# A two-layer step with hand-written engine orders: a column sum carried in 16 bits, and the orders of all engines written anew

## Chip, cores and metric

One core of a Trainium2 chip runs the kernel. The metric is the device time in microseconds (us) of one launch; the table of times shows the median of three runs.

## The reference

Four sequences of 1024 tokens, 512 wide, go through attention and a gated MLP, each followed by a residual addition and a layer norm:

```python
q = (x @ Wq)                      # 16 heads of 32; k and v have one head of 32
q, k = rope(q), rope(k)           # first 16 dims of each head
scores = q k^T * hd ** -0.5, causal, window of 128 keys
attn = softmax(scores);  out = (attn @ v) @ Wo + bo
x = layernorm(x + out)
gate = silu((x @ fp8(gate_w)) * gate_scale);  up = (x @ fp8(up_w)) * up_scale
x = layernorm(x + ((gate * up) @ fp8(down_w)) * down_scale)   # inner width 1536
```

The weights of the MLP are rounded to fp8 values inside the kernel.

## The kernel before

The 4096 tokens are 16 groups of 256 (`GROUPS`), each of two tiles of 128. For each group the same steps are done, and every step has a name, `NAME.args:group`. Most products are made from a high and a low part of one operand, so that a step on one engine is followed by a split on others. The steps that matter here, in the order of the data:

- `XT.half` transposes x on TensorE; ScalarE and VectorE split it. `KV` and `Q.a` are the products with the key/value and query weights. `KX` (L620) transposes keys and values back, VectorE's `KV` (L927 to L937) adds the halves and rotates the keys, ScalarE's `KH` (L795) and VectorE's `KH` (L955) split them.
- ScalarE's `KV` (L782) takes the absolute values of V and, with `accum_out`, their sum for each partition (`v_sum`, float32). TensorE's `KT` multiplies that sum, broadcast to 128 columns, with the two columns `v_weigh` (L641), then transposes the split keys (L644). Both land in `bank_a`. ScalarE's `KT` copies the keys to `k_stack` (L811). VectorE's `VB` takes the exponent of the sum (L942) and derives a scale for V from it; `VH` and `VL` split V by that scale.
- The rotated queries go to DRAM and back by DMA (`QP`, `QS` on the sync queue) into `q_stack`. `S.a.r` (L658) makes the scores of four heads; ScalarE (L821) and VectorE (L979, L982) merge the two key blocks under the mask and take the maximum. `E` is the exponential, `R` the reciprocal of the sums (L987), `N` on GpSimd (L1123) the normalisation, `PT` the transposition (L671) with its split (L834, L992), `PM` the masked copy (L999), `PV`/`PW` the products with V (L699), `O2`/`O3` their split, `WO` the output product (L569 to L571).
- `XB` on GpSimd (L1102) adds the bias to the residual that `LR` has loaded; `LN1`, `LNS`, `LN2` are the first layer norm; `X1T` transposes its result.
- For each of 12 blocks of the inner width: `G.i` and `U.i` (L733, L734), `A1`, `A2`, `B` on ScalarE, VectorE and GpSimd, and `DN.i` (L747). GpSimd's `B` is L1132. `Y`, `YA`, `YS`, `YN` and the store `ST` end the group.
- Only at the start: `C.k` loads one of 36 blocks of MLP weights, `WE` (L881), `WA` (L890) on VectorE and two `W` steps on ScalarE and GpSimd round it; `SW` splits the attention weights. `Z.n` is eight idle transposes into `down` on TensorE.

The order of the steps on each engine is written out by hand in strings. `FIRST` has the steps up to the end of iteration 2; `ORDER` is one iteration, in which `NAME:age` is the step of the group that is `age` behind; it is run, unrolled, for every n from `RAMP` = 3 to the end, and a step whose group does not exist is left out. So at the end the same order runs with gaps in it. All steps wait for each other by semaphores alone. In `ORDER`, TensorE's `KT:1` stands between `PV.1:2` and `PW.1:2`.

Of the kernel before, what the change touches and what calls it, by code (L numbers as in the profile page):

```python
# [36 lines left out]
P = 128  # L37
# [64 lines left out]
        S.0.1:1 E.0.0:1 A1.0:0 S.0.2:1 E.0.1:1 A1.1:0 S.0.3:1 W.24:0 B.0:0 PT.0.0:1 S.1.0:1 XT.0:2 A1.2:0 E.0.2:1
        S.1.1:1 W.25:0 PT.0.1:1 B.1:0 A1.3:0 XT.1:2 S.1.2:1 E.0.3:1 A1.4:0 S.1.3:1 PT.0.2:1 E.1.0:1 W.26:0 W.27:0
        B.2:0 KE:2 W.28:0 E.1.1:1 PT.0.3:1 B.3:0 QH.1:2 W.29:0 A1.5:0 E.1.2:1 E.1.3:1 QH.0:2 O2.0:1 B.4:0 KH:2 W.30:0
        W.31:0 B.5:0 W.32:0 A1.6:0 A1.7:0 B.6:0 PT.1.0:1 W.33:0 W.34:0 B.7:0 PT.1.1:1 W.35:0 A1.8:0 PT.1.2:1 A1.9:0
        KV:2 PT.1.3:1 KT:2 B.8:0 O2.1:1 A1.10:0 S.0.0:2 E.0.0:2 B.9:0 S.0.1:2
    """,
    "vector": """
        XT.0:0 SW.0:0 SW.1:0 XT.1:0 SW.2:0 WE.0:0 SW.3:0 WA.0:0 Q.0:0 IN:0 WE.1:0 Q.1:0 WA.1:0 WE.2:0 WA.2:0 SW.4:0
        WE.3:0 WE.4:0 KV:0 WA.3:0 WA.4:0 WE.5:0 KH:0 VB:0 WA.5:0 WE.6:0 WE.7:0 WA.6:0 S.0.0:0 WA.7:0 S.0.1:0 R.0.0:0  # L110
        S.0.2:0 WE.8:0 WE.9:0 PT.0.0:0 S.0.3:0 WA.8:0 WE.10:0 WA.9:0 WE.11:0 S.1.0:0 R.0.1:0 XT.0:1 PM.0.0:0 S.1.1:0
        R.0.2:0 WA.10:0 R.0.3:0 PT.0.1:0 XT.1:1 PM.0.1:0 WE.12:0 S.1.2:0 PT.0.2:0 WA.11:0 WA.12:0 S.1.3:0 PM.0.2:0
        WE.13:0 PT.0.3:0 VL:0 WE.14:0 PM.0.3:0 R.1.0:0 WA.13:0 KV:1 WA.14:0 O3.0:0 WE.15:0 WE.16:0 Q.0:1 WE.17:0
        WA.15:0 WA.16:0 KH:1 R.1.1:0 LN1.0:0 WE.18:0 WA.17:0 WE.19:0 R.1.2:0 R.1.3:0 LNS.0:0 PT.1.0:0 WA.18:0 PM.1.0:0
# [1084 lines left out]
```

## Time and profile before

| | |
|---|---|
| median of 3 runs | 1031.13 us (1030.66 to 1618.9) |
| the profiled execution | 1030.49 us |
| its span, first to last instruction | 1028.7 us |
| granted clock of TensorE, mean | 0.969 |
| TensorE, VectorE, ScalarE, GpSimd busy | 958.0, 824.3, 627.4, 447.9 us |

PE is TensorE's matmuls, PEld its weight loads (they run beside matmuls), DVE VectorE, ACT ScalarE, POOL GpSimd, SP the sync engine. L12 is a line of the kernel as printed. Granted clock 1.00 is TensorE's full speed, 2.4 GHz, and 0.50 is 1.2 GHz. In a timeline a row is the start, the duration, engine, line, operation, output and input; `x4` joins four instructions, and the bracket is idle time before the row with what ended it. Matmuls overlap their successors, so what one costs in a full stream is the distance between starts, not its duration.

### The profile page before, as it was taken

How to read it: one execution, taken by the hardware profiler on the slowest of the kernel's cores; microseconds unless marked ns; L12 is line 12 of the kernel's file. 1: busy time of each engine (PE TensorE's matmuls, PEld its weight loads, DVE VectorE, ACT ScalarE, POOL GpSimd, SP SyncE). 2: the span in 40 equal slices, each digit the busy share in tenths (PEclk: the TensorE clock that was granted, in tenths of full speed). 3: DMA queues.
4: the chain of work that ended last, by engine and by line, in shares of the span. 5: the costliest groups of instructions: out<-in, count | busy, mean ns of one | idle time of the engine just before them, and what ended most of it. 6: DMA issues, size and time to landing. Idle time of an engine off the chain costs nothing.

```text
span 1028.7 us, 21214 instructions
## 1 busy us (share of the span) xinstructions
PE 958.0 (93%) x7305; PEld 793.8 (77%) x7305; DVE 824.3 (80%) x1704; ACT 627.4 (61%) x1937; POOL 447.9 (44%) x576
## 2 busy tenths in 40 slices
...
GB/s 194 243 108 191 119 73 120 43 161 26 161 18 133 70 79 124 43 161 26 161 19 127 76 74 129 42 162 27 157 21 124 80 69 135 42 124 33 11 22 20
DMA packets 80154, 96.35 MB, mean 94 GB/s; under 512 B 9240, under 2 KB 60848, under 8 KB 75952
## 3 DMA queue, kind: packets, MB, share of 16 engines
...
## 4 chain that ended last, share of the span: by engine, by line
PE 86%; DVE 7%; issue 2%; ACT 2%; POOL 1%; DMA 1%; ACTq 0%; DVEq 0%; POOLq 0%
PE down L747 17%; PE gu L733 16%; PE gu L734 15%; PE pair L658 6%; PE turned L671 5%; PE turned L699 4%; PE turned L569 3%; PE pair L633 3%; PE pair L634 3%; PE turned L571 3%; PE pair L635 3%; PE turned L570 3%; PE turned L719 1%; PE turned L589 1%; DVE grid L890 1%
## 5 line engine op out<-in xcount | busy, mean ns | idle before, releaser
L827 ACT ACTIVATE prob<-prob,top 128x128 f32<-128x128 f32 x512 | 198.0, 391 | 23.3 <-DVE top L982 23.3
L1132 POOL TENSOR_TENSOR hid_lo<-mlp_tmp,hid_hi 128x256 fp32r<-128x256 f32 x192 | 141.4, 740 | 156.4 <-ACT hid_hi L860 156.2
L1123 POOL TENSOR_TENSOR prob<-prob,recip 128x512 f32<-128x512 f32 x128 | 139.9, 1099 | 127.3 <-DVE recip L987 127.0
L733 PE MATMUL gu<-x1t_hi,gate_q 128*128 128x256 f16 x768 | 180.5, 275 | 4.9 <-DVE mlp_tmp L1047 2.7
L733 PE MATMUL gu<-x1t_hi,up_q 128*128 128x256 f16 x768 | 179.9, 275 | 0.0
L734 PE MATMUL gu<-x1t_lo,gate_q 128*128 128x256 f16 x768 | 179.6, 274 | 0.0
L734 PE MATMUL gu<-x1t_lo,up_q 128*128 128x256 f16 x768 | 179.5, 274 | 0.0
L747 PE MATMUL down<-down_q,hid_hi 128*128 128x512 f32 x384 | 157.4, 410 | 0.0
L747 PE MATMUL down<-down_q,hid_lo 128*128 128x512 f32 x384 | 151.2, 394 | 0.0
L854 ACT ACTIVATE mlp_tmp<-gu,half_g 128x256 f32<-128x256 f32 x192 | 89.5, 467 | 60.4 <-PE gu L734 60.4
L834 ACT ACTIVATE pt<-turned 128x512 f16<-128x512 f32 x128 | 76.3, 596 | 79.0 <-PE turned L671 79.0
L860 ACT ACTIVATE hid_hi<-mlp_tmp 128x256 fp32r<-128x256 f32 x192 | 79.4, 413 | 71.8 <-DVE mlp_tmp L1047 62.4
L992 DVE SCALAR_TENSOR_TENSOR pt<-turned,pt 128x512 f16<-128x512 f32 x128 | 87.8, 686 | 28.7 <-ACT pt L834 26.9
L658 PE MATMUL pair<-k_stack,q_stack 128*128 128x256 f32 x512 | 94.2, 308 | 11.8 <-DVE prob L979 10.8
L733 PEld LDWEIGHTS gu<-x1t_hi,gate_q 128*128 128x128 bf16 x768 | 75.3, 98 | 35.2 <-issue 23.4
L821 ACT ACTIVATE prob<-pair,pos 128x512 f32<-128x512 f32 x128 | 87.4, 683 | 21.6 <-PE pair L658 19.0
L979 DVE COPY_PREDICATED prob<-seen_q,pair 128x512 f32<-128x512 uint8 x128 | 93.3, 729 | 8.2 <-ACT prob L821 7.6
L827 ACT ACTIVATION_READ_ACCUMULATOR prob<-prob,top 128x1 f32 x512 | 97.4, 190 | 0.0
L1041 DVE SCALAR_TENSOR_TENSOR mlp_tmp<-mlp_tmp,gu 128x256 f32<-128x256 f32 x192 | 79.0, 412 | 19.4 <-ACT mlp_tmp L854 19.3
L658 PEld LDWEIGHTS pair<-k_stack,q_stack 128*128 128x128 f32 x512 | 73.0, 197 | 27.8 <-DVE prob L979 14.6
L999 DVE TENSOR_TENSOR ptc<-pt,seen_h 128x1024 f16<-128x1024 f16 x128 | 92.7, 725 | 0.0
L1047 DVE SCALAR_TENSOR_TENSOR mlp_tmp<-gu,half_gu,mlp_tmp 128x256 f32<-128x256 f32 x192 | 91.4, 476 | 0.8
...
## 6 DMA issues: line engine op xcount, KB each, us to landing
...
```

Source lines behind the costliest of these rows:

```text
L658: last = nc.tensor.matmul(pair[:, n // 2, (n % 2) * 2 * P:(n % 2 + 1) * 2 * P], q_stack[:, a, HQ * r + n, :], keys, start=True, stop=True)
L733: nc.tensor.matmul(gu[:, i % 2, u, :], w[:, i, c, :], x1t_hi[:, c, :], start=(c == 0), stop=False)
L734: last = nc.tensor.matmul(gu[:, i % 2, u, :], w[:, i, c, :], x1t_lo[:, c, :], start=False, stop=(c == DC - 1))
L747: last = nc.tensor.matmul(down[:, a, :], part[:, i % HID, a * P:(a + 1) * P], down_q[:, i, :], start=(i == 0 and n == 0), stop=(i == IC - ...
L827: last = nc.scalar.activation(prob_of[a][:, h, :], prob_of[a][:, h, :], ACT.Exp, bias=top[:, h:h + 1], accum_out=total_of[a][:, h:h + 1])
L854: nc.scalar.activation(tanh_t[:, i % 2, :], gu[:, i % 2, 0, :], ACT.Tanh, scale=half_g[:, i:i + 1]).then_inc(tanh_done[0], 1)
L979: nc.vector.copy_predicated(p4, seen_q[:].unsqueeze(1).broadcast_to([P, HQ, P]), scores[:, :, 1, :]).then_inc(s_merged[0], 1)
L992: nc.vector.scalar_tensor_tensor(out=pt[:, r, 1, :, :].rearrange("p h n -> p (h n)"), in0=bank_c, scalar=P_SCALE, in1=pt[:, r, 0, :, :].re ...
L999: nc.vector.tensor_tensor(ptc[:, r, :, :, :].rearrange("p u h n -> p (u h) n"), pt[:, r, :, :, :].rearrange("p u h n -> p (u h) n"), seen_ ...
L1047: nc.vector.scalar_tensor_tensor(out=hid_t[:, i % 2, :], in0=gu[:, i % 2, 1, :], scalar=half_gu[:, i:i + 1], in1=silu_t[:, i % 2, :], op0= ...
L1123: nc.gpsimd.tensor_tensor(p4, p4, recip_of[a][:, HQ * r:HQ * r + HQ].unsqueeze(2) .broadcast_to([P, HQ, P]), ALU.mult).then_inc(normalised ...
L1132: nc.gpsimd.tensor_tensor(hid_lo[:, i % HID, :], hid_t[:, i % 2, :], hid_hi[:, i % HID, :].bitcast(F32), ALU.subtract).then_inc(hid_split[ ...
```

## The change

1. `v_size`, the sum, becomes bfloat16: ScalarE's `KV` waits for its own accumulation and copies `v_sum` to `v_size`; `v_weigh` is bfloat16 too. The product is a step of its own, `KB`, with its own semaphore (`size_full`), for which `VB` waits.
2. `FIRST` and `ORDER` are written anew for all five engines. In `ORDER`, `KB` and `KT` stand after `G.8`, ahead of `PT.1.0`; `PV.1` and `PW.1` stand together; `DN.3` stands between `PV.0` and `PW.0`; `KX` between `Q.0` and `Q.1`. In `FIRST`, TensorE makes `KV:0` ahead of `Q.0:0`, and VectorE makes `KV:0` ahead of most of the rounding.
3. The last iterations (n = 15 and on) come from a list of their own, `LAST`, in place of `ORDER` with gaps.

The arithmetic is otherwise the same. The diff's core:

```diff
 ORDER = { "tensor":
-        U.7:3 WO.0:2 G.8:3 PT.1.0:2 DN.4:3 U.8:3 PT.1.1:2 G.9:3 U.9:3 PT.1.2:2 DN.5:3 DN.6:3 PT.1.3:2 G.10:3 U.10:3
-        PV.1:2 KT:1 PW.1:2 S.0.0:1 G.11:3 WO.1:2 S.0.1:1 U.11:3 X1T.0:2 DN.7:3 S.0.2:1 DN.8:3 DN.9:3 X1T.1:2 S.0.3:1
-        DN.10:3 DN.11:3 G.0:2 U.0:2 S.1.0:1 PT.0.0:1 XT.0:0 G.1:2 U.1:2 G.2:2 U.2:2 S.1.1:1 DN.0:2 PT.0.1:1 G.3:2
-        U.3:2 XT.1:0 G.4:2 U.4:2 S.1.2:1 DN.1:2 G.5:2 U.5:2 DN.2:2 PT.0.2:1 KV:0 S.1.3:1 G.6:2 KX:0 U.6:2 PT.0.3:1
-        Q.0:0 DN.3:2 Q.1:0 PV.0:1 PW.0:1 G.7:2
+        U.7:3 WO.0:2 G.8:3 KB:1 KT:1 PT.1.0:2 DN.4:3 U.8:3 PT.1.1:2 DN.5:3 G.9:3 PT.1.2:2 DN.6:3 U.9:3 PT.1.3:2
+        G.10:3 U.10:3 PV.1:2 PW.1:2 S.0.0:1 G.11:3 WO.1:2 S.0.1:1 U.11:3 DN.7:3 X1T.0:2 DN.8:3 S.0.2:1 DN.9:3 X1T.1:2
+        DN.10:3 S.0.3:1 DN.11:3 G.0:2 U.0:2 PT.0.0:1 XT.0:0 S.1.0:1 G.1:2 U.1:2 G.2:2 U.2:2 DN.0:2 G.3:2 U.3:2
+        S.1.1:1 G.4:2 U.4:2 PT.0.1:1 XT.1:0 DN.1:2 G.5:2 S.1.2:1 U.5:2 DN.2:2 PT.0.2:1 KV:0 S.1.3:1 G.6:2 U.6:2
+        PT.0.3:1 Q.0:0 KX:0 Q.1:0 PV.0:1 DN.3:2 PW.0:1 G.7:2
...
 "vector" (its second half):
-        S.1.2:1 PT.0.2:1 PM.0.0:1 S.1.3:1 A1.5:2 VL:1 PM.0.1:1 PT.0.3:1 PM.0.2:1 Q.0:0 PM.0.3:1 A2.5:2 KV:0 R.1.0:1
-        O3.0:1 Q.1:0 R.1.1:1 A1.6:2 A2.6:2 LN1.0:1 A1.7:2 LNS.0:1 R.1.2:1 PT.1.0:1 A2.7:2 PM.1.0:1 KH:0 PT.1.1:1
-        A1.8:2 R.1.3:1 PM.1.1:1 PT.1.2:1 A2.8:2 A1.9:2 PM.1.2:1 PT.1.3:1 A2.9:2 PM.1.3:1
+        A2.4:2 S.1.2:1 YN.1:3 PT.0.2:1 S.1.3:1 PM.0.0:1 VL:1 PM.0.1:1 PM.0.2:1 PT.0.3:1 PM.0.3:1 KV:0 Q.0:0 A1.5:2
+        R.1.1:1 A1.6:2 A2.5:2 Q.1:0 R.1.2:1 O3.0:1 A2.6:2 KH:0 LN1.0:1 A1.7:2 LNS.0:1 PT.1.0:1 A2.7:2 PM.1.0:1
+        PT.1.1:1 A1.8:2 PM.1.1:1 R.1.3:1 A2.8:2 PT.1.2:1 VB:0 PM.1.2:1 PT.1.3:1 A1.9:2 PM.1.3:1
 "gpsimd":
-        B.4:2 QA:0 QH:0 XB:1 B.5:2 N.1.0:1 N.1.1:1 B.6:2 N.1.2:1 LNS.0:1 B.7:2 N.1.3:1 B.8:2 B.9:2 LNS.1:1 B.10:2
-        B.11:2 N.0.0:0 KV:0 N.0.1:0 N.0.2:0 B.0:1 B.1:1 YS.0:2 B.2:1 YS.1:2 N.0.3:0 B.3:1
+        B.3:2 N.1.0:1 B.4:2 QA:0 KV:0 QH:0 XB:1 B.5:2 N.1.1:1 LNS.0:1 B.6:2 N.1.2:1 N.1.3:1 B.7:2 B.8:2 B.9:2 LNS.1:1
+        B.10:2 B.11:2 N.0.0:0 B.0:1 N.0.1:0 YS.0:2 N.0.2:0 B.1:1 B.2:1 YS.1:2 N.0.3:0
 FIRST = { "tensor" (its start):
-        XT.0:0 XT.1:0 Q.0:0 Q.1:0 KV:0 SC:0 KX:0 KT:0 S.0.0:0 Z.6:0 S.0.1:0
+        XT.0:0 XT.1:0 KV:0 Z.6:0 Q.0:0 Q.1:0 KX:0 Z.2:0 SC:0 KB:0 KT:0 S.0.0:0 S.0.1:0
 "vector" (its start):
-        XT.0:0 SW.0:0 SW.1:0 XT.1:0 SW.2:0 WE.0:0 SW.3:0 WA.0:0 Q.0:0 IN:0 WE.1:0 Q.1:0 WA.1:0 WE.2:0 WA.2:0 SW.4:0
-        WE.3:0 WE.4:0 KV:0 WA.3:0 WA.4:0 WE.5:0 KH:0 VB:0 WA.5:0 WE.6:0 WE.7:0 WA.6:0 S.0.0:0
+        XT.0:0 SW.0:0 XT.1:0 SW.1:0 SW.2:0 WE.0:0 SW.3:0 WE.1:0 WA.0:0 Q.0:0 WE.2:0 Q.1:0 WE.3:0 KV:0 KH:0 WA.1:0 IN:0
+        VB:0 WA.2:0 WE.4:0 WA.3:0 WE.5:0 SW.4:0 WA.4:0 WE.6:0 WE.7:0 WA.5:0 S.0.0:0
+LAST = { "tensor" (its middle and its end):
...
+        S.1.3:15 G.6:14 U.6:14 PV.0:15 PW.0:15 G.7:14 U.7:14 WO.0:15
...
+        U.9:15 G.10:15 U.10:15 DN.6:15 DN.7:15 G.11:15 U.11:15 DN.8:15 DN.9:15 DN.10:15 DN.11:15
+ "gpsimd" (from group 15's scores on):
+        B.3:14 N.1.0:15 B.4:14 XB:15 B.5:14 N.1.1:15 N.1.2:15 B.6:14
...
-            for n in range(RAMP, GROUPS + AGES - 1):
+            for n in range(RAMP, GROUPS - 1):
                 peeled(n)
+            for group, s in steps_of(LAST[name]):
+                step(s, (None, group))
...
+                elif what == "KB":
+                    wait(pe, v_summed, g, 1)
+                    wait(pe, q_turned, g, 2)
+                    nc.tensor.matmul(bank_a[:, TILES * P:TILES * P + 2], v_size[:].broadcast_to([P, P]), v_weigh[:], start=True,
+                                     stop=True).then_inc(size_full[0], 1)
                 elif what == "KT":
                     wait(pe, k_split, g, 1)
                     wait(pe, q_turned, g, 2)
-                    wait(pe, v_summed, g, 1)
-                    nc.tensor.matmul(bank_a[:, TILES * P:TILES * P + 2], v_sum[:].broadcast_to([P, P]), v_weigh[:], start=True,
-                                     stop=True)
...
                     nc.scalar.activation(v_pair[:].rearrange("p k a n -> p (k a) n"), v_f, ACT.Abs, scale=V_PART,
-                                         accum_out=v_sum[:]).then_inc(v_summed[0], 1)
+                                         accum_out=v_sum[:]).then_inc(v_added[0], 1)
+                    wait(act, v_added, g, 1)
+                    nc.scalar.activation(v_size[:], v_sum[:], ACT.Copy).then_inc(v_summed[0], 1)
```

## Rows read from the trace of the kernel before

**Rows 1.** The page: busy time of each engine, its share and its instructions.
```profile
PE 958.0 (93%) x7305; PEld 793.8 (77%) x7305; DVE 824.3 (80%) x1704; ACT 627.4 (61%) x1937; POOL 447.9 (44%) x576
```
**Rows 2.** Windows: stretch, length, busy PE, PEld, DVE, ACT, POOL, clock, DMA share, GB/s.
```profile
40.00:80.00 40.00, 26.96 (x147) 22.55 (x146) 36.48 (x63) 27.83 (x94) 16.77 (x19) 0.67 0.58 168
80.00:120.00 40.00, 29.12 (x188) 21.45 (x187) 32.49 (x60) 17.64 (x43) 17.86 (x23) 0.85 0.61 161
178.00:236.00 58.00, 57.98 (x456) 48.59 (x455) 47.66 (x102) 37.59 (x120) 26.00 (x33) 1.00 0.34 90
```
**Rows 3.** The chain in order of time: the same two DN steps one iteration apart.
```profile
695.48 1.87 PE down L747 x8
...
753.45 1.84 PE down L747 x8
```
**Rows 4.** TensorE's timeline: the sum's product and KT, between PV.1 and PW.1.
```profile
744.11 0.38 PE L641 MATMUL pair<-v_weigh,v_sum 128*128 128x2 f32 x2
744.36 0.42 PE L644 MATMUL pair<-ident,k_part 128*128 128x128 f32 x2
744.70 0.40 PE L699 MATMUL turned<-ptc,v_hi 128*32 128x512 f16 x4
```
**Rows 5.** TensorE's timeline: KX, two transposes among G and U.
```profile
719.24 0.38 PE L620 MATMUL turned<-ident,k_part 128*128 128x128 f32 x2
719.46 0.27 PE L733 MATMUL gu<-x1t_hi,up_q 128*128 128x256 f16 x1
```
**Rows 6.** TensorE's timeline: the last matmuls of G.8, then PT.1.0.
```profile
733.95 0.27 PE L733 MATMUL gu<-x1t_hi,gate_q 128*128 128x256 f16 x1
734.06 0.27 PE L734 MATMUL gu<-x1t_lo,gate_q 128*128 128x256 f16 x1
734.32 0.63 PE L671 MATMUL turned<-ident,prob 128*128 128x128 f32 x4
```
**Rows 7.** Timelines of GpSimd and TensorE: N.1.3, and PT.1.3 that waits for it.
```profile
739.11 1.40 POOL L1123 TENSOR_TENSOR prob<-prob,recip 128x512 f32<-128x512 f32 x1 [0.18 <-DVE recip L987]
...
741.08 0.60 PE L671 MATMUL turned<-ident,prob 128*128 128x128 f32 x4
```
**Rows 8.** Timelines of the start: VectorE's KV:0, the load of q_stack, S.0.0:0.
```profile
33.69 0.28 DVE L927 COPY kv_f<-turned 128x128 f32<-128x128 f32 x1
...
31.44 2.43 SPq L510 DMA_DIRECT2D q_stack<-q_bounce  x4
...
39.48 1.19 PE L658 MATMUL pair<-k_stack,q_stack 128*128 128x256 f32 x4 [0.71 <-DVE v_bits L942]
```
**Rows 9.** Groups by line: VectorE's two rounding steps, busy us and mean ns.
```profile
L890 DVE SCALAR_TENSOR_TENSOR grid<-far,near 128x512 bf16<-128x512 fp8e4 x36 | 29.3, 819 | 0.0
...
L881 DVE TENSOR_SCALAR near<-stage 128x512 fp8e4<-128x512 f32 x36 | 20.5, 582 | 0.3 <-DVE half_gu L902 0.3
```
**Rows 10.** The two lines by themselves: shortest, median and longest duration in ns.
```profile
L890 DVE SCALAR_TENSOR_TENSOR grid<-far,near x36: 660/684/1760, 18.6 to 164.6; 128x512 bf16<-128x512 fp8e4 x36
...
L881 DVE TENSOR_SCALAR near<-stage x36: 409/420/1517, 16.2 to 157.1; 128x512 fp8e4<-128x512 f32 x36
```
**Rows 11.** Timelines near the end: XB:15, two PM of group 15, PV.0 and PW.0.
```profile
952.83 2.38 POOL L1102 TENSOR_TENSOR x<-x,bias_o 128x1024 f32<-128x1024 f32 x1 [4.23 <-DMA x<-in_L_attn_x]
...
953.52 2.84 DVE L999 TENSOR_TENSOR ptc<-pt,seen_h 128x1024 f16<-128x1024 f16 x2
...
953.66 0.40 PE L699 MATMUL turned<-pt,v_hi 128*32 128x512 f16 x4 [1.57 <-DVE pt L992]
...
956.42 0.62 PE L699 MATMUL turned<-ptc,v_hi 128*32 128x512 f16 x4 [1.93 <-DVE ptc L999]
```
**Rows 12.** A window after that wait, columns as in rows 2.
```profile
957.00:961.00 4.00, 4.00 (x28) 2.25 (x17) 1.63 (x4) 1.41 (x3) 1.99 (x3) 0.50 0.00 0
```
**Rows 13.** Timelines of the end: DN.7:15 behind U.11:15, and GpSimd's B.11:15.
```profile
1014.58 0.48 PE L747 MATMUL down<-down_q,hid_hi 128*128 128x512 f32 x1
...
1017.26 0.73 POOL L1132 TENSOR_TENSOR hid_lo<-mlp_tmp,hid_hi 128x256 fp32r<-128x256 f32 x1 [0.17 <-ACT hid_hi L860]
```

More of the change, by code:

```diff
@@ L102 @@
[L102 to L106, printed above, removed]
+        SW.0:0 XT.0:0 SW.1:0 SW.2:0 XT.1:0 SW.3:0 W.0:0 KE:0 W.1:0 QH.0:0 W.2:0 QH.1:0 SW.4:0 W.3:0 KV:0 KH:0 KT:0
@@ L110 @@
[L110 to L114, printed above, removed]
@@ L120 @@
-        WA.27:0 WE.29:0 WA.28:0 A2.5:0 WA.29:0 WE.30:0 R.1.1:1 R.1.2:1 O3.0:1 KH:2 WE.31:0 WE.32:0 A1.6:0 WA.30:0
-        Q.1:2 A2.6:0 WA.31:0 LN1.0:1 A1.7:0 WA.32:0 WE.33:0 A2.7:0 R.1.3:1 PT.1.0:1 WE.34:0 LNS.0:1 PT.1.1:1 WE.35:0
-        A1.8:0 PM.1.0:1 PT.1.2:1 A2.8:0 A1.9:0 PM.1.1:1 WA.33:0 PT.1.3:1 PM.1.2:1 WA.34:0 PM.1.3:1 A2.9:0 WA.35:0
+        XT.0:0 SW.0:0 XT.1:0 SW.1:0 SW.2:0 WE.0:0 SW.3:0 WE.1:0 WA.0:0 Q.0:0 WE.2:0 Q.1:0 WE.3:0 KV:0 KH:0 WA.1:0 IN:0
+        VB:0 WA.2:0 WE.4:0 WA.3:0 WE.5:0 SW.4:0 WA.4:0 WE.6:0 WE.7:0 WA.5:0 S.0.0:0 S.0.1:0 R.0.0:0 WA.6:0 S.0.2:0
@@ new lines @@
+        R.0.1:0 WA.7:0 PT.0.0:0 S.0.3:0 PM.0.0:0 PT.0.1:0 S.1.0:0 WE.8:0 WE.9:0 PM.0.1:0 S.1.1:0 WE.10:0 WA.8:0
+        R.0.2:0 VL:0 XT.0:1 R.0.3:0 S.1.2:0 WE.11:0 XT.1:1 WA.9:0 WA.10:0 R.1.0:0 PT.0.2:0 S.1.3:0 PT.0.3:0 PM.0.2:0
+        WE.12:0 WA.11:0 KV:1 Q.0:1 WA.12:0 PM.0.3:0 WE.13:0 WE.14:0 WA.13:0 O3.0:0 WE.15:0 WE.16:0 WA.14:0 WA.15:0
+        R.1.1:0 WE.17:0 Q.1:1 R.1.2:0 WA.16:0 R.1.3:0 LN1.0:0 WA.17:0 PT.1.0:0 PM.1.0:0 PT.1.1:0 WE.18:0 WA.18:0 KH:1
+        PT.1.2:0 WE.19:0 PM.1.1:0 PT.1.3:0 PM.1.2:0 PM.1.3:0 WE.20:0 WE.21:0 WA.19:0 O3.1:0 LNS.0:0 VB:1 LN2.0:0
```

120 lines of the change are left out of this document (86 added, 34 removed).

## The prediction

> **What bounds the kernel now.** First the page's busy times: TensorE is busy for 958.0 of 1028.7 us and VectorE for 824.3 [rows 1]. A share of 93% is an average, so the windows come next. In a stretch of a whole iteration, 178 to 236 us, TensorE is busy for 57.98 of 58.00 us while VectorE has 47.66 and GpSimd 26.00 [rows 2]. The reader is to see that no wait ends on TensorE there: another engine could only matter by making it wait. The chain in order of time says the same and gives the period: the DN steps of one iteration begin 753.45 - 695.48 = 57.97 us after those of the last [rows 3]. Between about 170 and 950 us the time is therefore the number of iterations times TensorE's stream.
>
> The start is another stage. From 40 to 80 us TensorE is busy for 26.96 of 40 us at a mean clock of 0.67, and VectorE for 36.48; from 80 to 120 us they have 29.12 and 32.49 [rows 2]. VectorE is the fuller engine, because it rounds the MLP's weights beside the first groups' attention, and TensorE waits for it. Its own idle time in these 80 us is 80 - 36.48 - 32.49 = 11.0 us. Near the end a third stage shows: TensorE waits 1.57 us for a PT split and 1.93 us for a masked copy [rows 11], and then runs for 4 us at 0.50 of its clock, 1.2 in place of 2.4 GHz [rows 12]. After the last DN only the second layer norm and the store are left, the same steps in the same order before and after.
>
> So there are three sums: the stream of an iteration, 13 times (n = 3 to 15); the start; and the end.
>
> **The sum in 16 bits.** Before, `KT` begins with the product of float32 operands, which the trace shows as two matmuls; it holds TensorE for 744.36 - 744.11 = 0.25 us and the two transposes for 744.70 - 744.36 = 0.34 us, 0.59 together [rows 4]. The two transposes of `KX`, of the same form, hold it for 719.46 - 719.24 = 0.22 us where they lie among G and U [rows 5]; behind G.8 and ahead of PT.1.0 there is such a place, while in `KT`'s old place matmuls on 32 columns followed. What a bfloat16 product of two columns costs no row shows. It is one matmul in place of two, so half of 0.25 is what I take, 0.12; the bounds are nothing and the 0.25 itself, since a narrower type is no reason for more. New cost 0.12 + 0.22 = 0.34, a saving of 0.25 us (0.12 to 0.37). The split between PV and PW isn't saved: `DN.3` now parts `PV.0` from `PW.0` as `KT` parted `PV.1` from `PW.1`.
>
> ScalarE pays for it with a wait for its own accumulation and one copy of a column, bounded by nothing and by the 0.34 us of a far larger step [rows 4]; it has 58.00 - 37.59 = 20 us free in an iteration [rows 2]. What is queued behind the copy is `KH`, and who waits for `KH` is VectorE's split and then `KT`. VectorE does `KH` directly behind `O3.0` and `A2.6`, and `O3.0` also releases `WO.0`, so the split is ready while TensorE is in `WO.0` and `G.8`, ahead of `KB`. I take nothing for it. `VB`'s added wait is for a product that ends before `kt_copied` is given.
>
> **The order in an iteration.** PT.1.0 needs the layer norm's `LN1.0` and stands directly behind `G.8`; the last matmul of `G.8` holds the engine for 734.32 - 734.06 = 0.26 us where the one ahead of it has 0.11 [rows 6]. So about 0.15 us is a wait, and `KB` and `KT` now stand in it. With it an iteration would save 0.40 us. I take 0.33, because other steps change their neighbours too (`S.1.0` now follows transposes) and the rows show differences of a tenth between neighbours, as `KT` and `KX` do.
>
> What else could take it back is a step that now comes late. The tightest that I find is PT.1.3. Before, GpSimd's N.1.3 runs from 739.11 to 740.51 and PT.1.3 starts at 741.08 [rows 7]: a margin of 0.57 us. VectorE now puts `PM.1.1` ahead of `R.1.3`, which releases N.1.3 some 0.6 us later, and the distance in TensorE's stream stays about the same, so the margin is near nothing. I take no stall, and 0 to 0.3 us for the range. Sum for 13 iterations: 13 x 0.33 = 4.3 us less, between 0 and 13 x (0.37 + 0.15 + 0.1) = 8.
>
> **The start.** S.0.0:0 starts at 39.48, last released by `VB`, which hangs on VectorE's `KV:0` at 33.69; that came after the output weights' split and five rounding steps. The queries' DMA was issued from 31.44 on and lands only a little earlier than S.0.0:0 starts [rows 8]. The new order does the keys 7 us or so earlier, but what is late next is `q_stack`, and its parts come from the same Q steps as before; only `Q.1` stands closer to `Q.0` on VectorE. So I take 1 us of the 11 that TensorE idled there, not more than 3.
>
> Then the rounding steps. L890 takes 819 ns in the mean and 684 in the median, L881 582 and 420 [rows 9, 10]: 36 x 0.135 + 36 x 0.162 = 4.9 + 5.8 = 10.7 us in which VectorE was held up inside an instruction. An order that knows of it can take part of it away. Together with the 11.0 us of idle time that is 21.7 us in the stage where VectorE bounds; I take a quarter, 5.4, since the groups' own chain of S, E, R, N, PT must still run through four engines, and bound it by nothing and by one half, 11. A misplaced step could also cost here; the waits seen in the rows are up to 2 us each, so +4 for two of them. The start: 6 us less, between 14 less and 4 more.
>
> These long durations have a cause in the rows: two PM take 2.84 us together while GpSimd's XB, 952.83 to 955.21, is running [rows 11], and in the stretch of rows 2 such pairs are simply hidden behind TensorE. The Trainium skill states it as a lock ("SBUF — State Buffer", section Who interferes with whom): a VectorE instruction with two SBUF inputs and a GpSimd instruction that reads SBUF can't run together, and the second waits for the whole of the first. The trace agrees: the first PM starts at 953.52 and both end 1.15 us after XB. By that rule alone all of the held time at the start could go, which is the second rival.
>
> **The end.** The waits of 1.57 and 1.93 us, and the 2.0 us that 4 us at half clock lose, are 5.5 us [rows 11, 12]. The new list puts S.1.3, G.6 and U.6 between PT.0.3 and PV.0 of group 15, 4 us of stream in place of DN.3 alone, and lets XB:15 run behind N.1.0, so both waits should go, and the clock with them. Against it: after U.11:15 four DN are left where there were five. Before, DN.7 starts at 1014.58 and GpSimd's last part is ready at 1017.26 + 0.73 = 1017.99, 3.4 us later [rows 13]; three DN ahead of DN.11 are 3 x 1.87 / 2 = 2.8 us [rows 3], so 0.6 us of wait is new. 5.5 - 0.6 = 4.9: 5 us less, between 7 less and 2 more.
>
> **The sum.** 4.3 + 6 + 5 = 15.3 us off the profiled execution's 1030.5 gives 1015.2. The median of the runs, 1031.1, stands 0.6 above it: 1016 us.
>
> **Rivals.**
> - *The start gains nothing* (its bound is the queries' DMA and VectorE's arithmetic, both unchanged). For it: VectorE was 91% busy from 40 to 80 us. Against it: 11 us of waits. 1016 + 6 = 1022. Chance 0.20.
> - *The start loses its collisions and half its waits*: 1 + 10.7 + 5.5 = 17 us in place of 6: 1016 - 11 = 1005. For it: the held time of rows 9 and 10 lies wholly in that stage. Against it: the groups' own chain. Chance 0.13.
> - *The change doesn't do what it says in the iteration*: the period stays 57.97, because the two columns cost what they did and a late step eats the rest. 1016 + 4.3 = 1020. Chance 0.12.
> - *A new wait in every iteration*, slower than before: GpSimd's N.1.3 comes after PT.1.3's turn, and TensorE stands still. It turns the sign from 15.3 / 13 = 1.2 us an iteration on; at 1.5 us the time is 1016 + 19.5 = 1035. For it: the margin near nothing. Against it: N.1.3 would have to slip by more than its own 1.40 us. Chance 0.10.
> - *The forecast*: 0.45.
>
> **How the numbers follow.** About 2%, 20.6 us, is what a measurement of this kernel can tell from no change. Below 1010.5 lie nearly all of the second rival and a little of the forecast's lower side: 0.15. Above 1051.8 lies only a new wait of nearly 3 us in each iteration: 0.02. The rest, 0.83, is within 2%. The range runs from the second rival to the far side of "no gain anywhere", 1004 to 1031: below it are a tenth, above it the last rival's tenth.
>
> **What would show it.** In the changed kernel: a window of an iteration with TensorE still 58 of 58 busy, but the same DN steps 57.6 us apart (step wrong if 57.97 or more); L641 as one matmul with under 0.15 us to the next start; S.0.0:0 at 37 to 39 us; means of L890 and L881 nearer to 684 and 420; the first undisturbed iteration some 6 us earlier; no bracket of over 1 us on L699 near 950 us and no stretch at 0.50 behind it; a short wait ahead of the last DN. What would make the prediction wrong is a bracket on L671 or L699 that comes back in every iteration, or a start in which S.0.0:0 comes later than 39.5.

## The result, and the profile after

The changed kernel takes 1025.56 us, the kernel before 1031.13 us in the same runs: a ratio of 0.9951, with an interval of 0.9939 to 0.9964. The ratio comes from the fast runs alone, so without the one run of 1618.9 us, and isn't the quotient of the two medians, 0.9946. By the medians that is 5.6 us less where 15 were forecast (1016 us); the time lies within the forecast's range. The profiled execution's span fell from 1028.7 to 1022.9 us.

The page of the changed kernel, busy time of each engine (answers to [rows 1]):

```profile
PE 953.7 (93%) x7289; PEld 782.2 (76%) x7289; DVE 841.6 (82%) x1704; ACT 623.5 (61%) x1953; POOL 451.2 (44%) x576
```

TensorE lost 16 matmuls (the second one of the sum, once per group) and ScalarE gained 16 copies. VectorE is 17 us busier with the same 1704 instructions, and nearly all of it is one step, its half of `KH` (the low part of the split keys). Groups by line, before and after:

```profile
L955 DVE TENSOR_TENSOR k_part<-k_rot,k_part 128x128 f32<-128x128 f32 x16 | 4.6, 287 | 0.4 <-ACT k_part L795 0.4
...
L1003 DVE TENSOR_TENSOR k_part<-k_rot,k_part 128x128 f32<-128x128 f32 x16 | 20.4, 1272 | 3.7 <-ACT k_part L842 3.7
```

The new order puts it beside GpSimd's XB in the undisturbed iterations. Timelines of GpSimd and VectorE in the changed kernel:

```profile
837.05 2.39 POOL L1150 TENSOR_TENSOR x<-x,bias_o 128x1024 f32<-128x1024 f32 x1
...
838.05 1.55 DVE L1003 TENSOR_TENSOR k_part<-k_rot,k_part 128x128 f32<-128x128 f32 x1
```

KH ends at 839.60, 0.16 us after XB. From 203 to 837 us TensorE's list of waits is empty, so this hold-up costs no time.

The forecast went by stages, so the comparison does too. `WO.0` stands at the head of an iteration on TensorE, behind one `U.7`, and its first matmul makes a good milestone. TensorE's timeline, the kernel before, `WO.0` of groups 2, 13, 14 and 15:

```profile
208.73 0.48 PE L569 MATMUL turned<-wo_hi,o_hi 128*128 128x512 f32 x1
...
846.36 0.48 PE L569 MATMUL turned<-wo_hi,o_hi 128*128 128x512 f32 x1
...
904.31 0.48 PE L569 MATMUL turned<-wo_hi,o_hi 128*128 128x512 f32 x1
...
961.07 0.78 PE L569 MATMUL turned<-wo_hi,o_hi 128*128 128x512 f32 x1
```

The same four in the changed kernel:

```profile
202.65 0.48 PE L612 MATMUL turned<-wo_hi,o_hi 128*128 128x512 f32 x1
...
837.82 0.48 PE L612 MATMUL turned<-wo_hi,o_hi 128*128 128x512 f32 x1
...
901.41 0.77 PE L612 MATMUL turned<-wo_hi,o_hi 128*128 128x512 f32 x1
...
954.49 0.48 PE L612 MATMUL turned<-wo_hi,o_hi 128*128 128x512 f32 x1
```

| stretch | before | after | difference |
|---|---|---|---|
| start to WO.0 of group 2 | 208.73 | 202.65 | -6.1 |
| group 2 to 13, 11 iterations | 637.63 (57.97 each) | 635.17 (57.74 each) | -2.5 |
| group 13 to 14 (iteration 15) | 57.95 | 63.59 | **+5.6** |
| group 14 to 15 (iteration 16) | 56.76 | 53.08 | -3.7 |
| group 15 to the end of the span | 67.63 | 68.41 | +0.8 |
| sum | 1028.7 | 1022.9 | -5.8 |

The 5.8 us are what the start's 6.1 come to. Behind it the iterations and iteration 16 gain 6.2 us, and iteration 15, the first in the list of its own, and the rest give 6.4 back. (A second profile of the changed kernel, run 8 below, has 62.25 us for iteration 15, 4.3 more than before.)

What answers to [rows 4]: the sum's product is one matmul, 0.03 us ahead of the transposes, and there is no gap ahead of PT.1.0. TensorE's timeline of the changed kernel:

```profile
726.11 0.17 PE L683 MATMUL pair<-v_weigh,v_size 128*128 128x2 bf16 x1
726.14 0.41 PE L689 MATMUL pair<-ident,k_part 128*128 128x128 f32 x2
726.39 0.60 PE L716 MATMUL turned<-ident,prob 128*128 128x128 f32 x4
```

What answers to [rows 8] and [rows 9]: the first scores start 1.0 us earlier and now wait for the queries' DMA, and the two rounding steps are shorter in the mean. TensorE's timeline, then the groups by line:

```profile
38.50 1.19 PE L703 MATMUL pair<-k_stack,q_stack 128*128 128x256 f32 x4 [7.60 <-DMA q_stack<-q_bounce]
```

```profile
L937 DVE SCALAR_TENSOR_TENSOR grid<-far,near 128x512 bf16<-128x512 fp8e4 x36 | 26.7, 753 | 0.2 <-DVE near L928 0.2
...
L928 DVE TENSOR_SCALAR near<-stage 128x512 fp8e4<-128x512 f32 x36 | 18.1, 518 | 0.0
```

And here is iteration 15, which lost the time. Timelines of VectorE, GpSimd and TensorE in the changed kernel, then windows with the columns of [rows 2]:

```profile
892.84 4.75 DVE L1047 TENSOR_TENSOR ptc<-pt,seen_h 128x1024 f16<-128x1024 f16 x3
...
893.62 2.82 POOL L1150 TENSOR_TENSOR x<-x,bias_o 128x1024 f32<-128x1024 f32 x1
...
897.64 0.40 PE L744 MATMUL turned<-ptc,v_hi 128*32 128x512 f16 x4 [1.92 <-DVE ptc L1047]
```

```profile
899.00:901.00 2.00, 2.00 (x11) 1.40 (x10) 0.75 (x1) 2.00 (x8) 0.89 (x1) 0.50 0.00 0
```

It is the picture of [rows 11] and [rows 12] again, one group earlier: three PM (the masked copies of the probabilities) beside XB (GpSimd's addition to the residual), a wait of TensorE for the last of them, and half the clock behind it. The PM end at 897.59, 1.15 us after XB, as the two in [rows 11] did. In group 15, where the kernel before had it, it is gone: the only wait for a masked copy there is 0.4 us, and the window behind it, 951 to 955 us, has a clock of 1.00. The list for the last iterations moved the collision from group 15 to group 14.

### The profile page after: what moved, and what is told of

The parts are those of the page before. It is cut to its first block, busy times and chain, and to the rows that moved or that the text cites. A ratio compares the mean times of both kernels' runs of the same rounds, so it can differ in the third digit from the quotient of the medians.

```text
span 1022.9 us, 21230 instructions
## 1 busy us (share of the span) xinstructions
PE 953.7 (93%) x7289; PEld 782.2 (76%) x7289; DVE 841.6 (82%) x1704; ACT 623.5 (61%) x1953; POOL 451.2 (44%) x576
## 4 chain that ended last, share of the span: by engine, by line
PE 83%; DVE 6%; ACT 3%; issue 3%; DMA 2%; POOL 1%; SPq 0%; ACTq 0%; DVEq 0%; POOLq 0%
PE down L792 16%; PE gu L778 16%; PE gu L779 15%; PE pair L703 6%; PE turned L716 5%; PE turned L744 4%; PE turned L612 3%; PE turned L614 3%; PE turned L613 3%; PE pair L676 2%; PE pair L678 2%; PE pair L677 2%; PE turned L632 1%; PE turned L764 1%; DVE ptc L1047 1%
## 5 line engine op out<-in xcount | busy, mean ns | idle before, releaser
L1171 POOL TENSOR_TENSOR prob<-prob,recip 128x512 f32<-128x512 f32 x128 | 142.7, 1116 | 73.1 <-DVE recip L1035 72.7
L792 PE MATMUL down<-down_q,hid_hi 128*128 128x512 f32 x384 | 164.1, 427 | 0.1
L881 ACT ACTIVATE pt<-turned 128x512 f16<-128x512 f32 x128 | 75.9, 593 | 83.6 <-PE turned L716 83.4
L703 PE MATMUL pair<-k_stack,q_stack 128*128 128x256 f32 x512 | 92.1, 304 | 15.9 <-DVE prob L1027 8.3
L1047 DVE TENSOR_TENSOR ptc<-pt,seen_h 128x1024 f16<-128x1024 f16 x128 | 98.0, 776 | 0.5
L703 PEld LDWEIGHTS pair<-k_stack,q_stack 128*128 128x128 f32 x512 | 75.7, 199 | 28.5 <-issue 14.7
```

Source lines behind the costliest of these rows:

```text
L703: last = nc.tensor.matmul(pair[:, n // 2, (n % 2) * 2 * P:(n % 2 + 1) * 2 * P], q_stack[:, a, HQ * r + n, :], keys, start=True, stop=True)
L792: last = nc.tensor.matmul(down[:, a, :], part[:, i % HID, a * P:(a + 1) * P], down_q[:, i, :], start=(i == 0 and n == 0), stop=(i == IC - ...
L1047: nc.vector.tensor_tensor(ptc[:, r, :, :, :].rearrange("p u h n -> p (u h) n"), pt[:, r, :, :, :].rearrange("p u h n -> p (u h) n"), seen_ ...
L1171: nc.gpsimd.tensor_tensor(p4, p4, recip_of[a][:, HQ * r:HQ * r + HQ].unsqueeze(2) .broadcast_to([P, HQ, P]), ALU.mult).then_inc(normalised ...
```

## Experiments

Each kernel below was profiled once and timed five times (run 3 eight times, run 5 eleven). A ratio's interval is about 0.25% wide, 2.6 us, so kernels closer than that are told apart by the stretches of their profiles alone. The start scatters: `WO.0` of group 2 lies between 201.8 and 205.1 us in the nine profiles of kernels with both the new first list and the new order. So this table gives the time and, from TensorE's timeline, each stretch by itself; "behind" is the span less the start. The kernel before took 1030.04 us beside runs 1 to 4, 1030.01 beside 5 to 8, 1029.63 beside 9 to 11 and 1029.87 beside 12.

| kernel | us | ratio to before | WO.0:2 at | iteration | 15 | 16 | rest | behind |
|---|---|---|---|---|---|---|---|---|
| before | 1031.13 | | 208.73 | 57.97 | 57.95 | 56.76 | 67.63 | 820.0 |
| changed | 1025.56 | 0.9951 | 202.65 | 57.74 | 63.59 | 53.08 | 68.41 | 820.2 |
| 1 order to the end | 1023.37 | 0.9936 [0.9923, 0.9950] | 202.21 | 57.74 | 57.76 | 55.66 | 69.78 | 818.4 |
| 2 XB:14 moved | 1024.19 | 0.9943 [0.9930, 0.9955] | 204.55 | 57.74 | 60.27 | 54.77 | 68.47 | 818.6 |
| 3 sum alone | 1027.14 | 0.9972 [0.9962, 0.9982] | 208.18 | 57.84 | 57.84 | 56.07 | 67.25 | 817.4 |
| 4 order, 32-bit sum | 1024.25 | 0.9950 [0.9938, 0.9963] | 201.77 | 57.90 | 62.30 | 52.77 | 68.25 | 820.2 |
| 5 old first list | 1030.69 | 1.0006 [0.9997, 1.0015] | 210.07 | 57.73 | 62.27 | 52.73 | 68.47 | 818.5 |
| 6 XB:14 waits | 1021.31 | 0.9916 [0.9903, 0.9930] | 204.42 | 57.73 | 60.47 | 52.74 | 68.46 | 816.7 |
| 7 iteration's order in 15 | 1021.40 | 0.9915 [0.9902, 0.9929] | 204.41 | 57.73 | 57.72 | 54.42 | 68.43 | 815.6 |
| 8 changed again | 1024.13 | 0.9943 [0.9930, 0.9955] | 202.19 | 57.75 | 62.25 | 52.73 | 68.46 | 818.7 |
| 9 before, XB:15 waits | 1026.35 | 0.9964 [0.9951, 0.9978] | 208.75 | 57.93 | 57.99 | 52.96 | 67.03 | 815.2 |
| 10 16-bit sum four times | 1025.05 | 0.9951 [0.9939, 0.9964] | 203.20 | 57.80 | 62.36 | 52.81 | 68.43 | 819.4 |
| 11 32-bit sum four times | 1036.60 | 1.0060 [1.0047, 1.0072] | 205.08 | 58.58 | 64.47 | 53.58 | 68.33 | 830.7 |
| 12 three parts together | 1023.31 | 0.9934 [0.9921, 0.9948] | 205.38 | 57.84 | 57.84 | 54.50 | 67.29 | 815.9 |

**1. Is the list of the last iterations the loss?** The new order of the iteration runs to the end, as the old one did before.

```diff
-            for n in range(RAMP, GROUPS - 1):
+            for n in range(RAMP, GROUPS + AGES - 1):
                 peeled(n)
-            for group, s in steps_of(LAST[name]):
-                step(s, (None, group))
```

> The changed kernel with LAST taken out: the new ORDER with gaps runs to the end, as before the change. The two traces, cut at WO.0:13, give 182.4 us for the end before the change (846.3 to 1028.7) and 185.1 us after it (837.8 to 1022.9). Theory A (the list of the last iterations is what costs): the end falls back to about 182.4 less 0.25 us for each of its two full iterations, 182, and the time from 1025.6 to about 1022.5. Theory B (the list gains its 5 us and something else in the end hides it): without it the time rises by about 5 us, to 1030. Theory C (the end is the same either way, the difference lies in where group 14's work is cut): 1025.6 within 1 us.

Measured 1023.37 us. Iteration 15 is an iteration like the others, 57.76. Iteration 16 takes 55.66 us, because PT.0.3:15 stands behind VL and three PM on VectorE, and the rest is 1.3 us longer. VectorE's timeline of this kernel:

```profile
944.24 0.68 DVE L1038 SCALAR_TENSOR_TENSOR pt<-turned,pt 128x512 f16<-128x512 f32 x1
...
1014.35 0.55 DVE L1121 TENSOR_SCALAR x<-x,mean_var,rstd 128x512 f32<-128x512 f32 x1 [0.71 <-POOL rstd L1132]
...
1016.76 0.55 DVE L1121 TENSOR_SCALAR x<-x,mean_var,rstd 128x512 f32<-128x512 f32 x1 [0.94 <-POOL rstd L1132]
```

PV.0:15 waits 3.6 us for the first of these. The last two are the layer norm's last steps, which the iteration's order does one half after the other, so VectorE waits for GpSimd twice. The list therefore has a good part (16 and the last steps) and a bad one (15). As a whole it neither gains nor loses against the order run to the end: from `WO.0` of group 13 on, this kernel takes 183.2 us and the changed one, timed and profiled again as run 8, 183.4, and the intervals of their times overlap. Theory A named the bad part rightly, but its 3 us less came from setting this run beside the first profile.

**2. XB:14 out of the way by hand.** GpSimd does it two steps later.

```diff
-        B.3:13 B.4:13 QA:15 XB:14 QH:15 N.1.0:14 N.1.1:14
+        B.3:13 B.4:13 QA:15 QH:15 N.1.0:14 XB:14 N.1.1:14
```

> The changed kernel with one step of LAST moved on GpSimd: XB:14 behind QH:15 and N.1.0:14 instead of ahead of QH:15. In its trace XB:14 runs for 2.82 us from 893.62, three PM take 4.75 us together from 892.84, PW.0:14 waits 1.92 us and 8 + 8 matmuls of G and U behind it take 3.00 us instead of 1.7. Theory A (VectorE's masked copies are held by XB): the three PM take about 2.0 us, the wait and the half clock go, 3 to 3.7 us less, 1022 to 1022.5 us. Theory B (PW.0 is late because Q, KV and A2 stand ahead of PM on VectorE, whatever GpSimd does): PM stay long or the wait stays, 1025.6 within 1 us. Against A stands that XB:14 is then wanted by LN1.0:14 at once: up to 1 us back.

Measured 1024.19 us, no less than the changed kernel's 1024.13 in run 8. The three PM take 2.58 us in place of 4.75 and PW.0's wait is gone, but XB:14 is now late for LN1.0:14 on VectorE, which waits 2.3 us for it, and iteration 16 is 2 us longer. The collision was real and so was the new wait.

**6. XB:14 held back by a wait instead.** Nothing is reordered.

```diff
                     wait(pool, r_in, g, 16)
+                    if off == GROUPS - 2 and reg is None:
+                        wait(pool, pt_masked, g, 4)
```

> The changed kernel, where in the last iterations GpSimd waits ahead of XB of group 14 until VectorE has made the last of the four PM.0 of that group: nothing is reordered. Theory A (the 2.82 us multiply of GpSimd holds VectorE's three PM at 4.75 us in place of some 2.6, PW.0 waits 1.92 for them and TensorE runs at half its clock behind that; XB moved behind QH by hand took this away and made LN1.0 wait instead): with the wait alone XB starts near 897, ends near 900, before LN1.0 asks for it; the three PM take 2.6 us, PW.0's wait and the half clock behind it are gone: 3 to 4 us less, 1022 us. Rival B (XB still is late for LN1.0, or QH, queued behind it, is late for what reads it): a wait on QH or XB near 900, and 1024 to 1025.5 us. Rival C (the half clock there has another reason): PM at 2.6 us but 16 G/U still take 3.0 us, 1024 us.

Measured 1021.31 us, 2.8 less than the changed kernel in the same runs (run 8). Timelines of VectorE, GpSimd and TensorE in this kernel:

```profile
893.60 1.66 POOL L1162 TENSOR_TENSOR q_cos<-q_cos,q_sin 128x512 f32<-128x512 f32 x1 [3.12 <-DVE q_sin L1013]
...
894.44 2.59 DVE L1047 TENSOR_TENSOR ptc<-pt,seen_h 128x1024 f16<-128x1024 f16 x3
...
897.17 2.37 POOL L1152 TENSOR_TENSOR x<-x,bias_o 128x1024 f32<-128x1024 f32 x1 [1.90 <-DVE ptc L1047]
...
897.46 0.40 PE L744 MATMUL turned<-ptc,v_hi 128*32 128x512 f16 x4
```

The PM take 2.59 us, XB begins where the last one ends and is itself shorter (2.37 for 2.82), and PW.0 waits for nothing. Even 2.59 us isn't three PM by themselves: the row above them is GpSimd's QA:15 (the addition in the queries' rotation), which runs until 895.26, 0.82 us into the first of them, and run 9 below has two PM in 1.28 us, so three would take some 1.9. QH:15 behind XB still waits 0.4 us for ScalarE (3.7 in run 8), so XB doesn't make it late. Iteration 15 falls by 1.8 us, from 62.25 to 60.47. So the collision is part of its surplus over an iteration's 57.7, not all of it.

**7. The iteration's order in iteration 15.** The list's first part is replaced by the order of 3 to 14; 16 and the rest keep the list (on GpSimd from N.0.0:15 on).

```diff
         U.7:12 WO.0:13 G.8:12 KB:14 KT:14 PT.1.0:13 DN.4:12
-        DN.5:12 U.8:12 PT.1.1:13 DN.6:12 G.9:12 PT.1.2:13
+        U.8:12 PT.1.1:13 DN.5:12 G.9:12 PT.1.2:13 DN.6:12
...
         WO.0:14 KB:15 KT:15 DN.4:13
```

> The changed kernel, where iteration 15, which has its own order in the list of the last iterations, runs in the order of the iteration (as 3 to 14 do); 16 and what is behind it keep the new list. Theory A (the loss at the end lies in the list's part for iteration 15, 63.6 us where the iteration's order takes 57.8; its part for 16 is good, 53.1 us where the iteration's order took 55.7): 57.8 + 53.1 + 58.8 + 9.7 = 179.4 us from WO.0 of group 13 to the end, where the changed kernel takes 185.1: 1020 us. Rival B (the quick 16 is only what 15 had in store, work put off or done ahead): 16 takes 55 to 57 us and the time is 1022 to 1024 us. Rival C (the order chosen for 16 collides with where the iteration's order leaves GpSimd and VectorE): over 1025 us.

Measured 1021.40 us. Iteration 15 takes 57.72 us, 4.5 less than in run 8, and 16 takes 54.42, 1.7 more: between theory A and rival B. TensorE has the same steps in iteration 15 under both lists, so the 1.7 us are not work that it did ahead. They show as waits for other engines in iteration 16: for GpSimd's normalisation 1.3 us where run 8 has 0.3, and for a PT split 0.9 where run 8 has none. TensorE's waits in iteration 16, run 7, then run 8:

```profile
PE turned L686 <- POOL prob L1141: 1.3, 2, 1.0
...
PE turned L716 <- POOL prob L1171: 0.3, 1, 0.3
```

Of the 4.5 us surplus 1.8 are the collision. In run 6's profile most of what is left, 1.6 us, is two waits of TensorE for VectorE's merge of the scores, ahead of S.0.1:14 and S.0.2:14:

```profile
PE pair L703 <- DVE prob L1027: 1.6, 2, 0.9
```

Run 7 has neither. Its list has G.11, DN.7 and DN.8 between the scores S.0.0, S.0.1 and S.0.2, and the changed one has them ahead or behind; that this is what makes the waits wasn't tried.

> The changed kernel once more, beside the three that follow, since they are all compared with it. Its times so far are 1024.7 to 1026.7 us. Every theory: 1025.5 again, within 1 us, and in the profile groups 2 to 13 in steps of 57.7, then 63.6, 53.1, 58.8 and 9.7 us.

Run 8 is the kernel as changed: 1024.13 us, 1.4 less than expected, while the kernel before took 1.1 less beside it than at first. Its three PM take 4.77 us and PW.0 waits 1.73 us, much as in the first profile, but the clock behind stays at 1.00, and iteration 15 is 1.3 us shorter (62.25 for 63.59). The window that had 0.50 in the first profile:

```profile
899.00:901.00 2.00, 2.00 (x15) 1.70 (x14) 0.63 (x1) 2.00 (x9) 1.25 (x2) 1.00 0.00 0
```

**9. Was the wait before really worth what the forecast gave it?** The kernel before, with the same wait for the last group's XB.

```diff
                     wait(pool, r_in, g, 16)
+                    if off == GROUPS - 1 and reg is None:
+                        wait(pool, pt_masked, g, 4)
```

> The kernel before, where GpSimd's XB of the last group waits until VectorE has made the last of the four PM.0 of that group (in the trace of before the two PM beside XB took 2.84 us for two, where one takes 0.7 alone, and TensorE waited 1.57 and 1.93 us for them and ran 4 us at half its clock). Theory A (the lock between XB and PM is what those waits are made of): the two PM take 1.3 us, the second wait and the half clock shrink: 1.5 to 3.5 us less than before, 1027.5 us. Rival B (VectorE's chain of PT, PM, KT copies ahead of the last PV is late anyway, or XB later makes the last layer norm late by as much): no difference, 1030 us. Rival C (XB waited for its transfer and falls past the PM with and without the new wait, in part): under 1 us.

Measured 1026.35 us, 3.3 less than before, from one wait on GpSimd: the upper end of theory A. VectorE's timeline, TensorE's waits from 940 to 965 us (us in total, times, longest), and the window of [rows 12]:

```profile
953.19 1.28 DVE L999 TENSOR_TENSOR ptc<-pt,seen_h 128x1024 f16<-128x1024 f16 x2
```

```profile
PE turned L699 <- DVE pt L992: 1.6, 1, 1.6
PE turned L699 <- DVE ptc L999: 0.4, 1, 0.4
```

```profile
957.00:961.00 4.00, 4.00 (x24) 3.00 (x23) 1.74 (x5) 2.32 (x10) 3.36 (x4) 1.00 0.00 0
```

The two PM take 1.28 us in place of 2.84. The wait for the masked copy fell from 1.93 to 0.4 us, the one for the PT split stayed, and iteration 16 fell from 56.76 to 52.96. So 1.5 us of wait were worth 3.8; the 4 us at half clock that followed it [rows 12] are 2.0 of the other 2.3. The new list's 53.08 in iteration 16 is the same gain, got by an order.

**3 and 4. The sum, and the order.** Run 3 is the kernel before with the 16-bit sum alone, run 4 the changed kernel with the 32-bit one.

```diff
-        v_sum, v_weigh, v_floor = sb("v_sum", [P, 1]), sb("v_weigh", [P, 2]), sb("v_floor", [P, 2])
+        v_sum, v_weigh, v_floor = sb("v_sum", [P, 1]), sb("v_weigh", [P, 2], BF16), sb("v_floor", [P, 2])
+        v_size = sb("v_size", [P, 1], BF16)
...
-                                         accum_out=v_sum[:]).then_inc(v_summed[0], 1)
+                                         accum_out=v_sum[:]).then_inc(v_added[0], 1)
+                    wait(act, v_added, g, 1)
+                    nc.scalar.activation(v_size[:], v_sum[:], ACT.Copy).then_inc(v_summed[0], 1)
```

> The kernel before with the 16-bit sum alone: the product stays in KT, between PV.1 and PW.1, all orders and the end as before. Theory A (the stream of TensorE is the bound, and one matmul of two columns costs 0.03 us as in the changed kernel's trace): 0.22 us less in each of 13 iterations, 2.9 us, and nothing at the start, where KT waits for the keys: 1028.2 us, period 57.75. Theory B (a wait takes its place, as PW.1 needs the last PM): period 57.97, 1031.1 us. Theory C (my half of 0.25 was right): period 57.85, 1029.5 us.

> The changed kernel with the sum back in float32: KB multiplies v_sum by float32 v_weigh, without ScalarE's copy; all orders stay the new ones. Theory A (the saving is TensorE's and each iteration shows it): period 57.72 + 0.22 = 57.94, the time 2.9 us more, 1028.5. Theory B (the new orders alone make the shorter period, and the product lies in PT.1.0's wait): period 57.72, 1025.6 within 0.7 us. The start can show the copy's own price: KB:0 waits 4.7 us for ScalarE, but S.0.0:0 waits for the queries' DMA, so nothing of it should come back.

The period with the sum alone is 57.84 for 57.97, and taking it back gives 57.90 for 57.74: the sum is worth 0.13 and 0.16 us, the new order 0.07 or 0.10. Run 3's period is that of theory C, which took half of 0.25; run 4's is near theory A, but its time didn't follow. Run 3's 2.9 us are more than 13 x 0.13 = 1.7; in its profile the start is 0.6, iteration 16 0.7 and the rest 0.4 shorter as well, for which no run gives a reason. In time the 32-bit sum can't be told from the 16-bit one under the new lists (0.9950 and, in run 8, 0.9943, intervals overlapping); the profiles differ by 1.5 us in the stretch behind `WO.0` of group 2.

**10 and 11. What one tiny product costs.** KB's matmul is issued four times into the same place, in 16 bits and, on run 4's kernel, in 32.

```diff
+                    for _ in range(3):
+                        nc.tensor.matmul(bank_a[:, TILES * P:TILES * P + 2], v_size[:].broadcast_to([P, P]), v_weigh[:], start=True, stop=True)
```

> The changed kernel with the 16-bit matmul KB issued four times in place of once, into the same place (the extra three change no value). It measures what one more of these tiny matmuls costs in TensorE's stream. Theory A (each costs what the distance between its start and the next shows, 0.03 us): 0.09 us more per iteration, 1.4 us over 16 groups: period 57.83. Rival B (a matmul that changes the weights costs some 0.06 to 0.12 us in the stream however few columns it moves, as the single passes of the 32-bit sum did): 0.2 to 0.36 per iteration, period 57.9 to 58.1, 3 to 6 us in all.

> The changed kernel with the 32-bit sum of before (as in the run of that sum alone, whose period was 57.90), issued four times in place of once. Theory A (each costs the two distances of 0.12 us that two passes show in the trace of before): 0.75 us more per iteration, period 58.65, 12 us in all. Rival B (two passes cost what the swap to 16 bits gave back, 0.16 us, plus a 16-bit one): 0.2 us each, 0.6 per iteration, period 58.5, 9.6 us in all.

TensorE's timelines, first of run 10, then of run 11:

```profile
727.17 0.22 PE L684 MATMUL pair<-v_weigh,v_size 128*128 128x2 bf16 x3
727.25 0.16 PE L685 MATMUL pair<-v_weigh,v_size 128*128 128x2 bf16 x1
```

```profile
736.00 0.73 PE L683 MATMUL pair<-v_weigh,v_sum 128*128 128x2 f32 x6
736.59 0.36 PE L684 MATMUL pair<-v_weigh,v_sum 128*128 128x2 f32 x2
```

Three more 16-bit products lengthen the period by 57.80 - 57.74 = 0.06 us, 0.02 each; three more 32-bit ones by 58.58 - 57.90 = 0.68, 0.23 each. The 16-bit one is theory A's, a little lower; the 32-bit one lies midway between theory A (0.25) and rival B (0.20), and its own rows give 736.81 - 736.00 = 0.81 for four, up to the start of the transposes. Changing one for the other should then give 0.2 us, and gives 0.13 to 0.16; where the difference goes wasn't tried.

**5. The start.** The changed kernel with the old first list; the few steps at its end that the new order places elsewhere were put in or taken out.

```diff
 FIRST = {
-        XT.0:0 XT.1:0 KV:0 Z.6:0 Q.0:0 Q.1:0 KX:0 Z.2:0 SC:0 KB:0 KT:0 S.0.0:0
+        XT.0:0 XT.1:0 Q.0:0 Q.1:0 KV:0 SC:0 KX:0 KB:0 KT:0 S.0.0:0
...
```

> The changed kernel with the old list for the first iterations (the few steps at its end that the new iteration's order places elsewhere are put in or taken out); the iteration and the last ones are those of the changed kernel. Theory A (the start gives the 6 us by which WO.0 of group 2 comes earlier, 202.65 in place of 208.73, and nothing behind it gives them back): WO.0 of group 2 at about 208.5 and a time of 1031.5 us, which is the time of the kernel before. Rival B (the 6 us are only a profile's scatter, or the first undisturbed iterations take them up): 1025.5 us, with the later milestones where they are in the changed kernel.

Measured 1030.69 us against 1024.13: under the new order the first list is worth 6.6 us, and all behind the start is unchanged. Theory A. But the start is 1.3 us longer here than in the kernel before, 210.07 for 208.73, and TensorE's timeline has a wait in iteration 3, behind the end of the old list, that is 0.4 us in the kernel before:

```profile
164.67 0.40 PE L748 MATMUL turned<-ptc,v_hi 128*32 128x512 f16 x4 [1.92 <-DVE ptc L1051]
```

So a part of the 6.6 us is the old list's bad fit to the new order.

**12. The parts that paid, together.** Run 3's kernel (old order to the end) with the new first list and run 9's wait.

> The three parts that paid when they were tried one at a time, on the kernel before and its order of the iteration, which runs to the end (no list for the last iterations): the changed kernel's list for the first iterations, the sum in 16 bits, and the wait that holds GpSimd's XB of the last group back until VectorE's four PM.0 are made. Theory A (the parts are independent: the start 6.6 us, the sum 2.9 us, the wait 3.3 us): 1030 - 12.8 = 1017 us, with WO.0 of group 2 near 203, steps of 57.84, 57.9 and 53 at the end. Rival B (the first list pays only together with the new order of the iteration, since its first steps stand where that order wants them): the start gives 0 to 3 us and 1020.5 to 1024 us. Rival C (the sum's 2.9 us came from the same waits at the end as the wait): 1018.5 us.

Measured 1023.31 us, not 1017: rival B. `WO.0` of group 2 is at 205.38, 3 us earlier than before, not 6. That alone is hardly outside the start's scatter, but TensorE's timeline shows a wait there that the changed kernel hasn't:

```profile
168.27 1.16 PE L655 MATMUL pair<-k_stack,q_stack 128*128 128x256 f32 x4 [1.88 <-DVE prob L978]
```

It lies after the first list has handed over to the old order, and run 5 has one of the same size behind the opposite handover. Iteration 16 takes 54.50 in place of 52.96, too, without a reason in any run. So the start's 6 us belong to the first list together with the order that follows it, and three gains that were measured alone did not add up: 12.8 us apart, 6.6 together.

## Why the forecast was wrong

**The start: right in size.** Forecast 6 us less, got 6.1 in the profiles and 6.6 in time (run 5). S.0.0:0 was to come 1 us earlier and did (38.50), then bound by the queries' load, as the step on it said. The rounding steps fell by 66 and 64 ns in the mean, 36 x 0.130 = 4.7 us of held time, where a quarter of held and idle time, 5.4, was taken. That quarter was a guess, and no run shows that these 4.7 us are what the start gained. The forecast also left out that the gain depends on the order behind it (runs 5 and 12).

**The iteration: right in kind, over-sized.** Forecast 0.33 us an iteration, measured 0.23, of which the sum is 0.13 to 0.16 where 0.25 was taken, and the order 0.07 to 0.10. In its own place the product takes 0.03 us where 0.12 was taken, the transposes 0.25 where 0.22, and the wait ahead of PT.1.0 is gone. That would be 0.31 + 0.15 = 0.46; half of it came back in small pieces among the neighbours, of which the forecast had allowed 0.07. No new wait came. The other error was to count 13 such iterations: iteration 15 has the list of its own.

**The end: the step that failed.** The forecast took 5 us off: waits of 1.57 and 1.93 us, 2.0 us of half clock, less 0.6 of a new wait. Measured from `WO.0` of group 13 to the end, the changed kernel is 2.7 us slower than before in the first profile and 1.1 in run 8. In iteration 16 the mechanism was right and the size 1.8 us too large: 3.7 of 5.5 us came. (S.1.3, G.6 and U.6 take 2.4 us there, not the 4 that the forecast gave them, and it was enough.) The step looked only at the place where the old waits were and put iteration 15, under its new list, at an ordinary iteration's gain; it took 5.6 us more than before, 4.3 in run 8. The forecast read that the new list moves XB:15 away from group 15's PM, and did not ask where the same list puts XB:14: directly behind QA:15, that is, beside three PM of group 14. That collision cost 1.8 us in the profiles and 2.8 in time (run 6). The rest of iteration 15's surplus, 2.7 us in run 6, is for the most part the two waits for the merge of the scores, and iteration 16 wins 1.7 us of the surplus back (run 7). In the new order of the iteration VectorE does the four PM ahead of KV and Q, and on GpSimd XB comes behind QH: there XB meets KH, for which nobody waits.

The prediction had the mechanism in hand, as it cited the Trainium skill for it ("SBUF — State Buffer", section Who interferes with whom): VectorE with two SBUF inputs and GpSimd reading SBUF shut each other out. Runs 6 and 9 agree: three PM take 4.77 us beside XB and 2.59 without it, two take 2.84 and 1.28. It was used to explain the old waits and not to test the new list. Its second rival stretched that rule as it was cited, by which "all of the held time at the start could go": of the two rounding steps L881 has one SBUF input alone and was held as well, 5.8 of the 10.7 us.

**The rivals.** None came true as it was told. A new wait did come, but in one iteration and not in thirteen. The new wait ahead of the last DN (0.6 us) isn't there as a wait; the last group is 0.8 us longer, in small pieces. The prediction also took 2% as what a measurement can tell from no change; the interval here is 0.13% to either side.

What stays open: which steps of the list make iteration 15's scores late, and why the stream's neighbours take back 0.2 us an iteration.

The best kernels here are runs 6 and 7, 1021.3 and 1021.4 us, both 0.3% below the changed kernel in the same runs and 0.8% below the one before. They can't be told apart.
